# Attention over 16 sequences: the first weighted values of each half step in one piece, the output copy one exponential later, and another spacing of the projections

## The chip, the cores and the metric

One core of a Trainium2 chip runs the whole program. The metric is the device time of one execution in microseconds (us). Five engines work side by side and wait for each other on semaphores: TensorE (PE, matrix products; PEld is its weight load), VectorE (DVE), ScalarE (ACT), GpSimd (POOL) and SyncE (SP), which here issues every transfer.

## What is computed

Sixteen sequences of 1024 tokens with 256 channels are normalised; an attention with 16 heads of 16 channels (four heads share one key and value group) and a gated feed-forward net are computed from the same normalised input, and the product of the two is added to the input:

```python
xn = _layernorm(x, axis=-1)
s = _L0_attn_ref(xn, Wq, Wk, Wv, Wo)       # q, k, v; softmax(q k^T / 4) v; @ Wo
g = _silu(_L0_ffn_ref(xn, w_gate, w_up, w_down))
x = x + s * g
```

## The kernel before

A first stage (`project`) computes q, k, v and the gate of all tokens and leaves them in memory. The second stage (`attend`), three quarters of the time, is what the change touches.

**Steps.** For each sequence (batch `b`) there are eight half steps: four groups of heads, two halves of 512 queries. A half step has eight steps (`kt` from 0 to 7), one for each tile of 128 keys; `s` counts the 64 steps of a batch. In a step, PE makes the scores of four heads (`scores`, j = 0 to 3, line 898): one product of 128 keys by 512 queries each. ACT takes the exponential of each (line 1005) into `probs`. Two steps later (`LAG = 2`) PE multiplies these with the values (`weighted_values`, line 911): four heads side by side, 32 output rows each, and in two parts of 256 queries: part 0 after the second score of a step, part 1 at the end of the step. They add up over the eight key tiles in one PSUM bank, `O_BANK`. When the eighth is in, ACT copies that bank to `o_sum` (`copy_outputs`, line 980), SP sends it away, and the bank may be started anew; the first values of the next half step wait for the copy (`o_copied`).

**Maxima.** The exponentials need the maximum of each row of scores beforehand. So PE also makes the scores of the half step two further on (`max_scores`, line 123, two products for each unit, two units a step), and DVE reduces each unit of 128 by 1024 to its negated maximum (line 152). The units go round two double banks (`ring_free`). Once a half step, at the end of step kt = 2 (`TURN_KT`), PE turns the finished maxima (`turn_max`, line 921), ACT reads them (`max_turned`, line 989), POOL splits them and SP sends them into the rows of `q_stack`.

**Banks.** The scores, the turned maxima and the output projections take three PSUM banks in turn (`S_BANKS = 3`, numbered by `S_USE`). Use number n may be written when use n - 3 has been read:

```python
pe.wait_ge(s_read, use + 1 - S_BANKS + read0)
```

**Projections.** While batch b is attended to, the outputs of batch b - 1 are multiplied with Wo: eight products of two matmuls (`project`, line 930), each at the end of a step that `PROJECT` names, ahead of part 1 of the values. ACT reads each (line 996), POOL applies the gate and adds the input. POOL makes their operand in `normalise` (line 1063) at s = 2 and s = 12.

Every engine works its list in the order in which it is written; nothing is reordered by a scheduler. On PE a step reads: score 0, two maximum products, score 1, values part 0, score 2, two maximum products, score 3, the turn or a projection where there is one, values part 1.

Of the kernel before, what the change touches and what calls it, by code (L numbers as in the profile page):

```python
# [27 lines left out]
BANK = 512  # L28
# [672 lines left out]
def attend(nc, psum, ident, maxima, x, w_o, gate_in, outputs, inverses, out, batches):  # L701
# [10 lines left out]
    KT, HALVES, QT, UNITS = maxima.KT, maxima.HALVES, maxima.QT, maxima.UNITS  # L712
# [5 lines left out]
    LAG = 2  # L718
# [11 lines left out]


    TURN_KT = 2
    PROJECT = {5 + 3 * n: (n // QT, n % QT) for n in range(KT)}

    def has_maxima(b, hs):

# [10 lines left out]
    for b in range(batches):  # L747
        for s in range(SLOTS):
            for j in range(PER_GROUP):
                S_USE[b, s, j] = len(S_USE)  # L750
            if turns_maxima(b, s):
                S_USE[b, s, "turn"] = len(S_USE)
            if b and s in PROJECT:
                S_USE[b, s, "project"] = len(S_USE)
# [3 lines left out]
    with ExitStack() as ctx:  # L758
# [3 lines left out]
        def sem(name):  # L762
            return ctx.enter_context(nc.semaphore(name))
# [21 lines left out]
        av_done = sem("av_done")  # L785
# [101 lines left out]
        @block.tensor  # L887
        def _(pe):
            pe.sem_inc(av_done, av0)

            def scores(b, s, j):

                g, half, kt = s // KT // HALVES, s // KT % HALVES, s % KT
                use = S_USE[b, s, j]
                rows = slice(j % 2 * maxima.TILE, j % 2 * maxima.TILE + ROWS)

                pe.wait_ge(s_read, use + 1 - S_BANKS + read0)
                pe.matmul(psum[:, use % S_BANKS], maxima.k_stack[rows, g, kt * P:(kt + 1) * P],  # L898
                          maxima.q_stack[rows, g, half, HEAD_AT[j]],
                          start=True, stop=True).then_inc(s_filled, 1)  # L900

            def weighted_values(b, s, part):

                kt, g = s % KT, s // KT // HALVES
                queries = slice(part * BANK // 2, (part + 1) * BANK // 2)
                if part == 0:
                    pe.wait_ge(s_read, S_USE[b, s, PER_GROUP - 1] + 1 + read0)
                if kt == 0 and part == 0:
                    pe.wait_ge(o_copied, HALF_STEPS * b + s // KT + copied0)
                for j in range(PER_GROUP):  # L910
                    ins = pe.matmul(psum[32 * j:32 * j + 32, O_BANK, queries], maxima.v_ones[:, g, kt],  # L911
                                    probs[:, kt % NR, HEAD_AT[j], queries],
                                    start=(kt == 0 and part == 0), stop=(kt == KT - 1), skip_group_check=True)
                ins.then_inc(av_done, 1)

            def turn_max(b, s):

                step, use = HALF_STEPS * b + s // KT + 1, S_USE[b, s, "turn"]
                pe.wait_ge(s_read, use + 1 - S_BANKS + read0)
                pe.wait_ge(maxima.ring_free, max_use(0, KT * (step - HALVES + 1), 0) + maxima.RING0)  # L920
                pe.transpose(psum[0:UNITS, use % S_BANKS, 0:P], maxima.minus_max[:, step % HALVES],  # L921
                             ident[:]).then_inc(s_filled, 1)

            def project(b, hq, t, use):

                pe.wait_ge(s_read, use + 1 - S_BANKS + read0)
                if t == 0:
                    pe.wait_ge(norm_done, HALVES * b + hq + 1 + norm0)
                for k in range(2):
                    ins = pe.matmul(psum[:, use % S_BANKS, 0:dim], o_norm_t[:, hq, k, t * P:(t + 1) * P], wo[:, k],  # L930
                                    start=(k == 0), stop=(k == 1))
                ins.then_inc(s_filled, 1)

            def late_values(b, s, part):

                if s >= LAG:
                    weighted_values(b, s - LAG, part)
                elif b:
                    weighted_values(b - 1, s - LAG + SLOTS, part)

            pe.wait_ge(wo_in, 16)
            pe.wait_ge(maxima.ones_done, 2)
            for b in range(batches):
                for s in range(SLOTS):
                    hs, kt = s // KT, s % KT
                    g, half = hs // HALVES, hs % HALVES
                    next_g = (g + 1) % GROUPS
                    if kt == 0:
                        pe.wait_ge(maxima.max_in[half], 2 * MAX_ROWS * 16 * (GROUPS * b + g + 1) + maxima.MAX_IN0)
                        if half == 0 and has_maxima(b, hs):  # L950
                            pe.wait_ge(maxima.loaded[next_g], 16 * maxima.LOADS * (b + 1 + (g + 1) // GROUPS))
                    for j in range(PER_GROUP):
                        scores(b, s, j)
                        if j % 2 == 0 and has_maxima(b, hs):
                            use = max_use(b, s, j // 2)
                            maxima.max_scores(pe, next_g, half, 2 * kt + j // 2, use, use)
                        if j == 1:
                            late_values(b, s, 0)
                    if turns_maxima(b, s):
                        turn_max(b, s)  # L960
                    if b and s in PROJECT:
                        project(b - 1, *PROJECT[s], S_USE[b, s, "project"])
                    late_values(b, s, 1)
            for s in range(SLOTS - LAG, SLOTS):
                for part in range(2):
                    weighted_values(batches - 1, s, part)
            for n in range(KT):
                project(batches - 1, n // QT, n % QT, S_USE[batches, n, "project"])

        @block.scalar  # L970
        def _(act):
            act.sem_inc(s_read, read0)
            act.sem_inc(o_copied, copied0)

            def copy_outputs(b, hs):

                g, half = hs // HALVES, hs % HALVES
                act.wait_ge(av_done, 2 * (SLOTS * b + KT * (hs + 1)) + av0)
                act.wait_ge(o_sent[half], 16 * (GROUPS * b + g) + o_sent0)
                nc.scalar.copy(o_sum[:, half], psum[:, O_BANK]).then_inc(o_copied, 1)  # L980

            def read_maxima(b, s):

                step, use = HALF_STEPS * b + s // KT + 1, S_USE[b, s, "turn"]
                half, turned = step % HALVES, psum[0:UNITS, use % S_BANKS, 0:P]
                act.wait_ge(s_filled, use + 1)
                if HALF_STEPS * b + s // KT:
                    act.wait_ge(max_split, HALF_STEPS * b + s // KT)
                nc.scalar.activation(max_turned[:, half], turned, ACT.Copy, scale=1.0 / maxima.MAX_UNIT).then_inc(s_read, 1)  # L989

            def read_projection(b, tile, use):

                act.wait_ge(s_filled, use + 1)
                if tile == 0:
                    act.wait_ge(stored, 16 * b + stored0)
                nc.scalar.copy(y_b[:, tile], psum[:, use % S_BANKS, 0:dim]).then_inc(s_read, 1)  # L996

            for b in range(batches):
                for s in range(SLOTS):
                    hs, kt = s // KT, s % KT  # L1000
                    act.wait_ge(av_done, 2 * (SLOTS * b + s - NR + 1) + av0)
                    for j in range(PER_GROUP):
                        use = S_USE[b, s, j]
                        act.wait_ge(s_filled, use + 1)  # L1004
                        nc.scalar.activation(probs[:, kt % NR, j], psum[:, use % S_BANKS],  # L1005
                                             ACT.Exp, scale=SCORE_SCALE).then_inc(s_read, 1)
                        if kt == LAG - 1 and j == 3:
                            if hs:
                                copy_outputs(b, hs - 1)
                            elif b:  # L1010
                                copy_outputs(b - 1, HALF_STEPS - 1)
                    if turns_maxima(b, s):
                        read_maxima(b, s)
                    if b and s in PROJECT:
                        hq, t = PROJECT[s]
                        read_projection(b - 1, QT * hq + t, S_USE[b, s, "project"])
            copy_outputs(batches - 1, HALF_STEPS - 1)
            for n in range(KT):
                read_projection(batches - 1, n, S_USE[batches, n, "project"])
# [25 lines left out]
        def _(pool):  # L1045
# [28 lines left out]
            for b in range(batches):  # L1074
                for s in range(SLOTS):
# [4 lines left out]
                    if b and s == 12:  # L1080
                        normalise(b - 1, 1)
                    if b and s in PROJECT:
                        hq, t = PROJECT[s]
# [55 lines left out]
```

## Time and profile before

| | us |
|---|---|
| median of three runs (3308.21 to 3312.71) | 3309.15 |
| profiled execution, its own time | 3308.9 |
| span of its profile, first to last instruction | 3307.1 |
| PE busy in the span | 3187.4 |
| DVE busy | 2777.6 |
| ACT busy | 2591.3 |
| POOL busy | 697.7 |

Busy times are sums over stages with different limits, and a matmul's end is modelled, so PE's share says that PE always had something in flight, not that it worked at its peak. What a step costs is read from the distance between the starts of like instructions.

### The profile page before, as it was taken

What the parts mean: (1) busy time and instruction counts of PE and PEld (TensorE: products, weight loads), DVE (VectorE), ACT (ScalarE), POOL (GpSimd) and SP (SyncE); (2) the same over time, 40 slices, a digit from 0 to 9 for tenths busy, and PEclk for the clock granted to TensorE, in tenths of its full rate; (3) what the DMA queues carried; (4) which work ended last, traced back from release to release, by engine and by line L of the source; (5) the groups of instructions that cost most, each with busy time, mean ns of one, the idle gap of its engine ahead of it and who ended that gap; (6) DMA issues with size and microseconds to landing.
All of it is one profiled execution on the core that took longest, in us unless ns stands there. A gap on an engine that the chain in (4) does not pass through costs nothing.

```text
span 3307.1 us, 74850 instructions
## 1 busy us (share of the span) xinstructions
PE 3187.4 (96%) x29379; PEld 1101.2 (33%) x29379; DVE 2777.6 (84%) x2999; ACT 2591.3 (78%) x5025; POOL 697.7 (21%) x903
## 2 busy tenths in 40 slices
PE   7999999997999999999999999999999999999997
PEld 3555555551222222222222222222222222222222
DVE  5555555559999999999999999999999999999992
ACT  2443444335989898989899999999998989898986
POOL 3544454440020202020101111110102020202012
PEclk9999999997999999999999999999999999999999
DMA  3223222331232222323242322222233222232311
GB/s 95 86 82 89 76 82 86 88 93 30 72 73 82 67 85 60 95 54 96 53 106 58 99 78 68 78 70 79 70 87 67 86 62 85 60 95 53 103 56 65
DMA packets 323493, 253.64 MB, mean 77 GB/s; under 512 B 126848, under 2 KB 283776, under 8 KB 323200
## 3 DMA queue, kind: packets, MB, share of 16 engines
q1 hardware_dynamic: 323200, 249.56, 27.7%
q8 instruction: 205, 3.36, 0.4%
q14 instruction: 88, 0.72, 0.1%
HBM read 155.06 MB, written 93.32 MB: 75 GB/s over the span
## 4 chain that ended last, share of the span: by engine, by line
PE 59%; ACT 15%; issue 2%; DMA 0%; POOL 0%; ACTq 0%; DVE 0%; POOLq 0%; SPq 0%
PE psum L911 29%; PE psum L898 16%; ACT probs L1005 13%; PE psum L123 10%; PE psum L930 4%; ACT o_sum L980 2%; PE psum L921 1%; DMA inv_wide<-inverses 0%; ACTq L1004 0%; DMA inverses<-inv_b 0%; POOL y_b L1070 0%; DMA wo<-w_o 0%; DVE minus_max L152 0%; POOL o_norm_t L1063 0%; POOL y_b L1072 0%
## 5 line engine op out<-in xcount | busy, mean ns | idle before, releaser
L152 DVE TENSOR_REDUCE minus_max<-psum 128x1 f32<-128x1024 f32 x2048 | 2351.6, 1216 | 143.7 <-PE psum L123 116.1
L1005 ACT ACTIVATE probs<-psum 128x512 f32<-128x512 f32 x4096 | 2194.0, 597 | 193.4 <-PE psum L898 121.9
L911 PE MATMUL psum<-probs,v_ones 128*32 128x256 f32 x16384 | 1309.2, 391 | 50.3 <-ACT o_sum L980 50.3
L898 PE MATMUL psum<-q_stack,k_stack 50*128 50x512 f16 x4096 | 1249.7, 383 | 4.9 <-DMA wo<-w_o 4.8
L123 PE MATMUL psum<-k_stack,q_stack 48*128 48x512 f16 x4096 | 1224.4, 385 | 15.7 <-DVE minus_max L152 14.5
L911 PEld LDWEIGHTS psum<-probs,v_ones 128*32 128x32 f32 x16384 | 326.5, 108 | 849.1 <-issue 428.2
L898 PEld LDWEIGHTS psum<-q_stack,k_stack 50*128 50x128 f16 x4096 | 251.8, 93 | 866.9 <-ACT probs L1005 739.4
L1054 POOL CAST max_parts<-max_turned 16x128 f16<-16x128 f32 x127 | 35.5, 280 | 1645.1 <-ACT max_turned L989 1645.1
L442 DVE SCALAR_TENSOR_TENSOR h_t<-psum,silu_gate 128x512 f32<-128x512 f32 x192 | 132.8, 692 | 224.0 <-ACT silu_gate L673 224.0
L564 PE MATMUL psum<-xn_high,w_half 128*128 128x512 f16 x768 | 292.3, 381 | 8.8 <-issue 8.8
L564 PE MATMUL psum<-xn_low,w_half 128*128 128x512 f16 x768 | 292.1, 380 | 0.0
L496 POOL TENSOR_TENSOR h_low<-h_t,h_high 128x512 f16<-128x512 f32 x192 | 222.2, 1157 | 292.6 <-DVE h_high L445 292.6
L673 ACT ACTIVATE silu_gate<-psum 128x512 f32<-128x512 f32 x192 | 114.6, 597 | 197.5 <-PE psum L564 195.8
L123 PEld LDWEIGHTS psum<-k_stack,q_stack 48*128 48x128 f16 x4096 | 218.4, 94 | 33.0 <-DVE minus_max L152 30.2
L1070 POOL TENSOR_TENSOR y_b<-y_b,gate_b 128x256 f32<-128x256 f32 x128 | 92.7, 724 | 508.3 <-ACT y_b L996 508.1
L564 PE MATMUL psum<-w_half,h_high 128*128 128x256 f16 x768 | 171.6, 273 | 1.3 <-POOL h_low L496 1.3
L564 PE MATMUL psum<-w_half,h_low 128*128 128x256 f16 x768 | 171.3, 273 | 0.0
L930 PE MATMUL psum<-wo,o_norm_t 128*128 128x256 f32 x512 | 146.2, 411 | 15.8 <-POOL o_norm_t L1063 11.9
L690 ACT ACTIVATE gate_t<-psum 128x512 f32<-128x512 f32 x64 | 38.2, 597 | 142.6 <-PE psum L564 142.6
L541 PE MATMUL psum<-xn_t,wq 128*128 128x512 f32 x256 | 117.0, 600 | 4.2 <-DVE wk L433 4.2
L660 ACT CAST parts<-psum 128x512 f16<-128x512 f32 (+1 forms) x96 | 49.4, 514 | 89.5 <-PE psum L541 75.4
L445 DVE CAST h_high<-h_t 128x512 f16<-128x512 f32 x192 | 110.0, 573 | 6.5
(76 smaller groups left out, 1469.7 us busy)
## 6 DMA issues: line engine op xcount, KB each, us to landing
q_stack<-q_parts SPq DMA_DIRECT2D x768, 64.0 KB, 2.6
outputs<-o_sum SPq DMA_DIRECT2D x128, 256.0 KB, 2.0
x_t<-x SPq DMA_DIRECT2D x32, 512.0 KB, 4.4
q_parts<-parts SPq DMA_DIRECT2D x64, 256.0 KB, 2.1
gate_rows<-gate_t SPq DMA_DIRECT2D x32, 512.0 KB, 3.2
x_b<-x SPq DMA_DIRECT2D x16, 1024.0 KB, 7.7
gate_b<-gate_rows SPq DMA_DIRECT2D x16, 1024.0 KB, 10.4
o_b<-outputs SPq DMA_DIRECT2D x64, 256.0 KB
```

The lines of the kernel that those rows point to most:

```text
L123: ins = pe.matmul(self.psum[:, self.ring_bank(at) + tile], self.q_stack[rows, g, half, j, queries], self.k_stack[rows, g, tile * BANK:(til ...
L152: self.nc.vector.tensor_reduce(self.minus_max[:, half, unit:unit + 1], self.psum[:, bank:bank + 2].rearrange("p a n -> p (a n)"), AX.X, AL ...
L442: nc.vector.scalar_tensor_tensor(h_t[:, m], psum[:, 5 + 2 * (m % 2)], H_SCALE / XN_SCALE, silu_gate[:, m % 2], ALU.mult, ALU.mult).then_in ...
L445: nc.vector.tensor_copy(h_high[:, m], h_t[:, m]).then_inc(h_high_done, 1)
L496: nc.gpsimd.tensor_tensor(h_low[:, m], h_t[:, m], h_high[:, m], ALU.subtract).then_inc(h_low_done, 1)
L541: ins = pe.matmul(psum[:, bank], wq[:, k, r * P:(r + 1) * P], xn_t[:, sub, k], start=(k == 0), stop=(k == KD - 1))
L564: ins = pe.matmul(out, lhs, rhs, start=(n == 0), stop=(n == len(products) - 1))
L673: nc.scalar.activation(silu_gate[:, m % 2], psum[:, 4 + 2 * (m % 2)], ACT.Silu, scale=WEIGHT_SCALE / XN_SCALE).then_inc(silu_done, 1)
L898: pe.matmul(psum[:, use % S_BANKS], maxima.k_stack[rows, g, kt * P:(kt + 1) * P], maxima.q_stack[rows, g, half, HEAD_AT[j]], start=True, s ...
L911: ins = pe.matmul(psum[32 * j:32 * j + 32, O_BANK, queries], maxima.v_ones[:, g, kt], probs[:, kt % NR, HEAD_AT[j], queries], start=(kt == ...
L930: ins = pe.matmul(psum[:, use % S_BANKS, 0:dim], o_norm_t[:, hq, k, t * P:(t + 1) * P], wo[:, k], start=(k == 0), stop=(k == 1))
L1005: nc.scalar.activation(probs[:, kt % NR, j], psum[:, use % S_BANKS], ACT.Exp, scale=SCORE_SCALE).then_inc(s_read, 1)
```

## The change

Four things are written differently.

- In the first key tile of a half step (kt == 0) the values are no longer made in two parts. At the place of part 0 nothing is issued; at the end of the step the four heads follow with all 512 queries, and `av_done` is raised by two at once. Because of the lag this takes place in step kt = 2 of the half step, behind the turn.
- The wait for `o_copied` goes with them, to the end of that step.
- ACT copies the outputs of the half step before not behind the last exponential of step kt = 1, but behind the first exponential of step kt = 2.
- The projections stand at s = 4, 7, 12, 15, 20, 23, 28, 31 in place of 5, 8, 11, 14, 17, 20, 23, 26.

```diff
-    PROJECT = {5 + 3 * n: (n // QT, n % QT) for n in range(KT)}
+    PROJECT = {KT * (n // 2) + (4, 7)[n % 2]: (n // QT, n % QT) for n in range(KT)}
...
             def weighted_values(b, s, part):
 
                 kt, g = s % KT, s // KT // HALVES
-                queries = slice(part * BANK // 2, (part + 1) * BANK // 2)
-                if part == 0:
+                if kt == 0 and part == 0:
+                    return
+                queries = slice(0 if kt == 0 else part * BANK // 2, (part + 1) * BANK // 2)
+                if kt == 0 or part == 0:
                     pe.wait_ge(s_read, S_USE[b, s, PER_GROUP - 1] + 1 + read0)
-                if kt == 0 and part == 0:
+                if kt == 0:
                     pe.wait_ge(o_copied, HALF_STEPS * b + s // KT + copied0)
                 for j in range(PER_GROUP):
                     ins = pe.matmul(psum[32 * j:32 * j + 32, O_BANK, queries], maxima.v_ones[:, g, kt],
                                     probs[:, kt % NR, HEAD_AT[j], queries],
-                                    start=(kt == 0 and part == 0), stop=(kt == KT - 1), skip_group_check=True)
-                ins.then_inc(av_done, 1)
+                                    start=(kt == 0), stop=(kt == KT - 1), skip_group_check=True)
+                ins.then_inc(av_done, 2 if kt == 0 else 1)
...
-                        if kt == LAG - 1 and j == 3:
+                        if kt == LAG and j == 0:
                             if hs:
                                 copy_outputs(b, hs - 1)
                             elif b:
```

On PE, step kt = 2 before, from its score 0 to score 0 of step 3 (L898 scores, L123 maximum products, L911 values, L921 the turn):

```order
L898 MATMUL psum<-q_stack,k_stack 128x512 [waits s_read]
L123 MATMUL psum<-k_stack,q_stack 128x512 [waits ring_free]
L123 MATMUL psum<-k_stack,q_stack 128x512
L898 MATMUL psum<-q_stack,k_stack 128x512 [waits s_read]
L911 MATMUL psum<-probs,v_ones 32x256 [waits o_copied,s_read]
L911 MATMUL psum<-probs,v_ones 32x256 x3
L898 MATMUL psum<-q_stack,k_stack 128x512 [waits s_read]
L123 MATMUL psum<-k_stack,q_stack 128x512 [waits ring_free]
L123 MATMUL psum<-k_stack,q_stack 128x512
L898 MATMUL psum<-q_stack,k_stack 128x512 [waits s_read]
L921 MATMUL psum<-ident,minus_max 16x128 [waits ring_free,s_read]
L911 MATMUL psum<-probs,v_ones 32x256 x4
```

And the same step of the changed kernel, where later lines stand two further down (L913 values, L923 the turn):

```order
L898 MATMUL psum<-q_stack,k_stack 128x512 [waits s_read]
L123 MATMUL psum<-k_stack,q_stack 128x512 [waits ring_free]
L123 MATMUL psum<-k_stack,q_stack 128x512
L898 MATMUL psum<-q_stack,k_stack 128x512 [waits s_read] x2
L123 MATMUL psum<-k_stack,q_stack 128x512 [waits ring_free]
L123 MATMUL psum<-k_stack,q_stack 128x512
L898 MATMUL psum<-q_stack,k_stack 128x512 [waits s_read]
L923 MATMUL psum<-ident,minus_max 16x128 [waits ring_free,s_read]
L913 MATMUL psum<-probs,v_ones 32x512 [waits o_copied,s_read]
L913 MATMUL psum<-probs,v_ones 32x512 x3
```

The four scores and the turn now follow each other with no values between, and all values of the first key tile stand last.

On ACT, from the exponentials of step kt = 1 to those of step kt = 3 before (L1005 exponentials, L980 the output copy, L989 the turned maxima):

```order
L1005 ACTIVATE probs<-psum 128x512 [waits s_filled,av_done]
L1005 ACTIVATE probs<-psum 128x512 [waits s_filled] x3
L980 COPY o_sum<-psum 128x512 [waits o_sent1,av_done]
L1005 ACTIVATE probs<-psum 128x512 [waits s_filled,av_done]
L1005 ACTIVATE probs<-psum 128x512 [waits s_filled] x3
L989 ACTIVATE max_turned<-psum 16x128 [waits max_split,s_filled]
```

And in the changed kernel (L1007, L982, L991 are the same three):

```order
L1007 ACTIVATE probs<-psum 128x512 [waits s_filled,av_done]
L1007 ACTIVATE probs<-psum 128x512 [waits s_filled] x3
L1007 ACTIVATE probs<-psum 128x512 [waits s_filled,av_done]
L982 COPY o_sum<-psum 128x512 [waits o_sent1,av_done]
L1007 ACTIVATE probs<-psum 128x512 [waits s_filled] x3
L991 ACTIVATE max_turned<-psum 16x128 [waits max_split,s_filled]
```

The copy has moved from ahead of the first exponential of step 2 to between the first and the second.

## Rows read from the trace of the kernel before

**Rows 1.** The page's first lines: span, then busy us of each engine.

```profile
span 3307.1 us, 74850 instructions
PE 3187.4 (96%) x29379; PEld 1101.2 (33%) x29379; DVE 2777.6 (84%) x2999; ACT 2591.3 (78%) x5025; POOL 697.7 (21%) x903
```

**Rows 2.** Waits: engine, line, waited for: us in total, times, longest.

```profile
PE psum L911 <- ACT o_sum L980: 50.3, 127, 0.7
```

**Rows 3.** Timeline of ACT over one half step: start, us, instruction, count, [idle before].

```profile
1504.31 0.59 ACT L980 COPY o_sum<-psum 128x512 f32<-128x512 f32 x1
1504.78 2.35 ACT L1005 ACTIVATE probs<-psum 128x512 f32<-128x512 f32 x4
...
1507.42 15.47 ACT L1005 ACTIVATE probs<-psum 128x512 f32<-128x512 f32 x28 [0.16 <-PE psum L898]
1522.77 0.59 ACT L980 COPY o_sum<-psum 128x512 f32<-128x512 f32 x1
```

**Rows 4.** Timeline of PE over step kt = 2 of that half step.

```profile
1504.03 0.39 PE L898 MATMUL psum<-q_stack,k_stack 50*128 50x512 f16 x1
...
1505.05 0.64 PE L911 MATMUL psum<-probs,v_ones 128*32 128x256 f32 x8 [0.41 <-ACT o_sum L980]
...
1506.16 0.28 PE L921 MATMUL psum<-ident,minus_max 128*16 128x128 f32 x1
...
1506.36 0.64 PE L911 MATMUL psum<-probs,v_ones 128*32 128x256 f32 x8
...
1506.94 0.39 PE L898 MATMUL psum<-q_stack,k_stack 50*128 50x512 f16 x1
```

**Rows 5.** Timeline of PE in an ordinary step (the last row half its group).

```profile
1509.18 0.39 PE L898 MATMUL psum<-q_stack,k_stack 50*128 50x512 f16 x1
...
1509.41 0.38 PE L898 MATMUL psum<-q_stack,k_stack 50*128 50x512 f16 x1
1509.72 0.64 PE L911 MATMUL psum<-probs,v_ones 128*32 128x256 f32 x8
1510.29 0.39 PE L898 MATMUL psum<-q_stack,k_stack 50*128 50x512 f16 x1
...
1510.83 0.42 PE L911 MATMUL psum<-probs,v_ones 128*32 128x256 f32 x4
```

**Rows 6.** Timeline of ACT in narrow windows: single exponentials of steps 1, 2, 3.

```profile
1503.83 0.59 ACT L1005 ACTIVATE probs<-psum 128x512 f32<-128x512 f32 x1
...
1505.26 0.63 ACT L1005 ACTIVATE probs<-psum 128x512 f32<-128x512 f32 x1
...
1507.42 0.60 ACT L1005 ACTIVATE probs<-psum 128x512 f32<-128x512 f32 x1 [0.16 <-PE psum L898]
```

**Rows 7.** Timelines of ACT and PE where a projection waits for an exponential.

```profile
1624.42 0.60 ACT L1005 ACTIVATE probs<-psum 128x512 f32<-128x512 f32 x1
...
1625.07 1.13 PE L930 MATMUL psum<-wo,o_norm_t 128*128 128x256 f32 x4 [0.26 <-ACT probs L1005]
```

**Rows 8.** Timeline of DVE: one reduction at step 2, then fifteen behind it.

```profile
1503.84 1.22 DVE L152 TENSOR_REDUCE minus_max<-psum 128x1 f32<-128x1024 f32 x1
...
1507.58 17.06 DVE L152 TENSOR_REDUCE minus_max<-psum 128x1 f32<-128x1024 f32 x15
```

**Rows 9.** Timeline of PE: first score of a projection's step, and of the next.

```profile
1574.80 0.39 PE L898 MATMUL psum<-q_stack,k_stack 50*128 50x512 f16 x1
...
1578.08 0.39 PE L898 MATMUL psum<-q_stack,k_stack 50*128 50x512 f16 x1
```

**Rows 10.** Timeline of ACT: output copies; four half steps lie between the last two.

```profile
1384.57 0.59 ACT L980 COPY o_sum<-psum 128x512 f32<-128x512 f32 x1
...
1403.33 0.59 ACT L980 COPY o_sum<-psum 128x512 f32<-128x512 f32 x1
...
1485.85 0.59 ACT L980 COPY o_sum<-psum 128x512 f32<-128x512 f32 x1
```

**Rows 11.** Timeline of POOL: the operand of the first projections of a batch.

```profile
1407.09 2.35 POOL L1063 TENSOR_TENSOR o_norm_t<-o_b,inv_wide 128x1024 f32<-128x1024 f32 x1
```

## Prediction

> **What bounds the kernel now.** I read the page first. PE, DVE and ACT are all busy for most of the span [rows 1], so the page does not say which of them is the limit; it has to be read from the pace of like instructions. In an ordinary step PE makes two scores, two maximum products and one part of the values in 1510.29 - 1509.18 = 1.11 us, twice a step, so a step is 2.22 us [rows 5]. DVE, when it works without a pause, takes (17.06 - 1.22)/14 = 1.13 us for a unit [rows 8], so two units in 2.26 us: a little slower than PE, and its lag grows over a half step. ACT starts a second exponential 0.47 to 0.48 us after the first where nothing holds it (0.48 from the last exponential of step 1 to the copy, 0.47 from the copy to the next exponential) [rows 3, 6]: 4 x 0.48 = 1.92 us a step, so ACT has some 0.3 us a step to spare and waits for PE at each pair.
>
> Then the place of the change. A half step lasts 1522.77 - 1504.31 = 18.46 us [rows 3]; seven steps of 2.22 make 15.54, so step kt = 2 lasts 2.92, and PE's rows have it as 1506.94 - 1504.03 = 2.91 us [rows 4]. Of the 0.69 above an ordinary step the turn takes 1506.36 - 1506.16 = 0.20 and the rest is the first values standing still until the copy is done: 0.41 us idle in that row [rows 4], 127 times, 50.3 us in all [rows 2]. DVE needs 16 x 1.13 = 18.10 of the 18.46 us, so it catches up in that pause.
>
> The change moves the wait of 0.41 us to the end of the step. What has to be found is whether anything else now holds PE in that step.
>
> **Step kt = 2 of the changed kernel, part by part.** Time 0 is the start of score 0 on PE.
>
> The turn takes a bank like a score. Its use number is that of score 3 plus one, so the use three before it, whose reading it waits for, is score 1 of the same step. And the first exponential is now followed by the copy, so score 1 is read behind the copy. The chain is:
>
> - Score 0 to its exponential at the start of a step: 1507.42 - 1506.94 = 0.48 [rows 4, 6].
> - First exponential to the copy, as now from the last exponential of step 1: 1504.31 - 1503.83 = 0.48 [rows 3, 6]. The values of the half step before end ahead of score 0 on PE, so the copy itself waits for nothing.
> - Copy to the second exponential, as now to the first: 1504.78 - 1504.31 = 0.47 [rows 3].
> - The exponential: 0.63 for those just behind a copy [rows 6].
> - Its end to PE's start: 1624.42 + 0.60 to 1625.07 is 0.05 [rows 7].
>
> The turn starts at 0.48 + 0.48 + 0.47 + 0.63 + 0.05 = 2.11. Before it started at 1506.16 - 1504.03 = 2.13 [rows 4]. So although PE has no values ahead of it, the turn is no earlier. The scores ahead of it have time to spare: score 2 needs the last exponential of step 1, which ends 0.39 after time 0; the second maximum product needs the reduction of the unit before, which ends at 1503.84 + 1.22 = 1505.06, at 1.03 [rows 4, 8], so score 3, one score later (1509.41 - 1509.18 = 0.23 [rows 5]), starts near 1.3 and is done by 1.7. Both hide behind the 2.11.
>
> Behind the turn (0.20 [rows 4]) stand all the values, where half of them stood. One half takes 1506.94 - 1506.36 = 0.58 until the next score [rows 4]. It consists of two passes of four matmuls; the second pass adds 0.64 - 0.42 = 0.22 us for 256 queries [rows 5]. With 512 queries each pass is 0.22 longer: 0.58 + 0.44 = 1.02. The copy is over at 0.96 + 0.59 = 1.55 [rows 3] and no longer holds them.
>
> The next step starts at 2.11 + 0.20 + 1.02 = 3.33 against 2.91: **+0.42 us a half step**. The work of part 0, which used to lie beside the exponentials behind the copy, now comes after everything. Queued behind the values on PE are the scores of step 3, and ACT waits for those: the second half of the exponentials is done (the fourth starts near 1.43 + 2 x 0.48 = 2.4) and the maxima are read at about 2.9, both before 3.33 + 0.48. So nothing covers the 0.42. Half steps with both a copy and a turn: 126. 126 x 0.42 = 53 us.
>
> On what is known only by bounds: the values in one piece were never run. Four passes of 0.22 with nothing else are 0.88, two halves 1.16. The second exponential may take 0.60 as elsewhere [rows 6]; and PE may start 0.15 behind it, as the values now do behind the copy (1504.31 + 0.59 to 1505.05 [rows 3, 4]). The step is then from 2.08 + 0.20 + 0.88 = 3.16 to 2.21 + 0.20 + 1.16 = 3.57, the addition from 0.25 to 0.66. I take 0.42: the middle terms are rows of this very place.
>
> For the exponentials' pace there is also a figure in the Trainium skill, page "ScalarE: Activation LUTs", section on what a table load costs: an activation with immediate scale and bias takes 186 ns and 0.833 ns an element, and two in a row overlap by some 93 ns, by which 512 elements follow each other after 520 ns. The trace has 470 to 480 ns here. By the page the chain would be about 0.07 longer and the sum some 9 us higher; the row is used.
>
> **The projections.** One in an ordinary place makes its step 1578.08 - 1574.80 = 3.28 us, 1.06 above 2.22 [rows 9]. In a batch they add 82.52 (1485.85 - 1403.33) - 4 x 18.46 = 8.68 for eight [rows 3, 10]: eight at 1.06 are 8.48, and the rest is that two stand badly, at s = 17 (just ahead of a copy) and s = 26 (behind a turn, where PE idles 0.26 us [rows 7]). None of the new places, kt = 4 and 7, touches a copy or a turn: -0.20 us a batch, 15 batches, -3 us; bounds 0 and -3. The first one moves from s = 5 to s = 4 and needs POOL's product, over at 1407.09 + 2.35 = 1409.44 [rows 11]. Step 2 of that half step starts 0.28 before its copy of 1403.33, so that is 6.4 us after its score 0; the new projection is due at 3.33 + 2.22 + some 1.65 = 7.2. It is covered by 0.8 us; if POOL came 1 us later it would cost 15 x 0.2 = 3 us.
>
> One half step a batch is longer for another reason, 1403.33 - 1384.57 = 18.76 [rows 10]: DVE inverts the sums there. The 0.30 above the others is made before step 2 and stays. SP's order is the same; its sends of outputs start about 0.7 us later, and the next maxima, behind them on its queue, are wanted only six steps on.
>
> **Sum.** 53 - 3 = +50 us on the profiled 3308.9 us: 3359. The median of the runs is 0.25 us above that execution, so the two need no correction. From the bounds: 126 x 0.25 - 3 = +29, 3338; 126 x 0.66 + 0 = +83, 3392.
>
> **The rivals.** A change within 0.2% (6.6 us) is what a measurement of this kernel can tell from none.
>
> *The pause simply goes (faster).* If the turn had not to wait for the second exponential, PE would need three pair distances of 0.23, then 0.31 from score 3 to the turn [rows 5], 0.20 and 1.02: 2.22 in place of 2.91, -0.69. In the 60 half steps with projections all of it would count, -41; elsewhere DVE's 18.10 is the floor, -0.36 in 50 half steps, -18; none in those of 18.76. With the projections -62: 3247. For it speaks that 50 us of named waiting leave PE; against it that the bank rule puts the copy between PE and its turn. It decides at a turn that starts by 2.91 - 1.02 - 0.20 = 1.69; the chain has 2.11. Even a copy that cost ACT nothing gives 1.64, -0.05, in all 3300. A rule speaks for this rival: the Trainium skill, page "TensorEngine Tiling (Array Packing)", section "Key Properties", says that changing the tiling mode drains PE, and the change takes out two such changes a half step. The rows agree that it costs something, 0.31 from a score to the values against 0.23 from score to score. But what it saves lies in time in which PE waits for ACT.
>
> *The wait only changes its place.* The turn waits about as long as the values did, and the longer values are paid by the two changes of mode: within 0.05 us a half step, 3302 to 3312. Against it: the turn starts as before, and 0.44 us of passes behind it have nowhere to go.
>
> *The wait spreads (slower still).* If the second maximum product had to wait one reduction more, 1.13 us, score 3 would start at 2.4, the turn at 2.75, and the step would be 3.97: +1.06, in all +131, 3440. DVE's ring asks for the unit before the last only, so I give it little.
>
> **Chances.** The chain as forecast, slower by 29 to 83 us: 0.83. Slower still: 0.06. Unchanged: 0.03. Faster, between 3247 and 3300: 0.08. The predicted time is that of the chain, 3359; the range is its own bounds, 3338 to 3392, which leave out no more than 2 in 10. Faster by over 0.2%: 0.08; within it: 0.03; slower: 0.89.
>
> **What the profile of the changed kernel would show.** The wait of the values for the copy (127 times, 50.3 us) is gone; in its place the turn, and it alone, waits for an exponential, some 0.4 us each time (2.11 less the end of score 3's product), 126 times. Half steps without projections last 18.88 us. The values of 512 queries take 1.02 us up to the next score. Each projection adds 1.06. DVE idles 0.4 us more in each half step. I am wrong if the turn starts before 1.7 us, if the values in one piece are well under 1 us, or if some engine other than ACT holds PE in step 2.

## Result and the profile after

The changed kernel takes 3357.22 us (median of four executions) against 3310.07 us of the kernel before on the same chip: ratio 1.0142, interval 1.0127 to 1.0156, slower. One of the four was slow (3839.52 us, at a granted clock of 0.78 against 0.99 in the others) and is left out of the ratio. The forecast was 3359. The profiled execution took 3356.98 us, and its span is 47.6 us longer than before [rows 1]:

```profile
span 3354.7 us, 72802 instructions
PE 3207.0 (96%) x28355; PEld 1084.9 (32%) x28355; DVE 2765.3 (82%) x2999; ACT 2585.8 (77%) x5025; POOL 696.9 (21%) x903
```

PE has 1024 matmuls fewer, since 1024 of the pieces are now 512 queries wide, and is busy longer all the same. In the waits of PE (us in total, times, longest), the one for the copy [rows 2] is gone, the turn has one of the same size, and a wait for DVE ahead of a maximum product, 14.5 us in all before, has grown, which the forecast did not name:

```profile
PE psum L923 <- ACT probs L1007: 53.9, 126, 0.6
...
PE psum L123 <- DVE minus_max L152: 39.4, 104, 1.1
...
PE psum L913 <- ACT o_sum L982: 0.2, 1, 0.2
```

PE over step kt = 2 of a half step without a projection, from score 0 to score 0 of step 3 (to be read beside [rows 4]):

```profile
1519.67 0.39 PE L898 MATMUL psum<-q_stack,k_stack 50*128 50x512 f16 x1
...
1519.90 0.61 PE L898 MATMUL psum<-q_stack,k_stack 50*128 50x512 f16 x2
1520.78 0.39 PE L123 MATMUL psum<-k_stack,q_stack 48*128 48x512 f16 x2 [0.26 <-DVE minus_max L152]
1521.00 0.38 PE L898 MATMUL psum<-q_stack,k_stack 50*128 50x512 f16 x1
1521.79 0.28 PE L923 MATMUL psum<-ident,minus_max 128*16 128x128 f32 x1 [0.41 <-ACT probs L1007]
1521.99 1.07 PE L913 MATMUL psum<-probs,v_ones 128*32 128x512 f32 x8
1522.99 0.39 PE L898 MATMUL psum<-q_stack,k_stack 50*128 50x512 f16 x1
```

The step takes 1522.99 - 1519.67 = 3.32 us in place of 2.91. The turn starts 2.12 after score 0, as it did before (2.13), though no values stand ahead of it any more; the values behind it take 1.00 us instead of 0.58. ACT over the same time, and to the next copy (beside [rows 3]; the first row is a narrow window with the first exponential alone):

```profile
1520.16 0.60 ACT L1007 ACTIVATE probs<-psum 128x512 f32<-128x512 f32 x1
...
1520.65 0.58 ACT L982 COPY o_sum<-psum 128x512 f32<-128x512 f32 x1
1521.12 1.60 ACT L1007 ACTIVATE probs<-psum 128x512 f32<-128x512 f32 x3
1522.56 0.25 ACT L991 ACTIVATE max_turned<-psum 16x128 f32<-16x128 f32 x1
1523.47 16.12 ACT L1007 ACTIVATE probs<-psum 128x512 f32<-128x512 f32 x29 [0.67 <-PE psum L898]
1539.49 0.58 ACT L982 COPY o_sum<-psum 128x512 f32<-128x512 f32 x1
```

The copy stands between the first and the second exponential, and ACT, which had 0.16 us idle behind the turned maxima, now has 0.67: it waits for the scores of step 3, which wait for the values. A half step is 1539.49 - 1520.65 = 18.84 us. With the two projections it is 1619.45 - 1598.48 = 20.97 (beside [rows 10]):

```profile
1598.48 0.58 ACT L982 COPY o_sum<-psum 128x512 f32<-128x512 f32 x1
...
1619.45 0.58 ACT L982 COPY o_sum<-psum 128x512 f32<-128x512 f32 x1
```

### The profile page after: what moved, and what is told of

Read it like the earlier page. It is cut to its first block, busy times and chain, and to the rows that moved or that the text cites. A ratio compares the mean times of both kernels' runs of the same rounds, so it can differ in the third digit from the quotient of the medians.

```text
span 3354.7 us, 72802 instructions
## 1 busy us (share of the span) xinstructions
PE 3207.0 (96%) x28355; PEld 1084.9 (32%) x28355; DVE 2765.3 (82%) x2999; ACT 2585.8 (77%) x5025; POOL 696.9 (21%) x903
## 4 chain that ended last, share of the span: by engine, by line
PE 68%; ACT 6%; issue 2%; DMA 0%; POOL 0%; DVE 0%; ACTq 0%; POOLq 0%; SPq 0%
PE psum L913 34%; PE psum L898 18%; PE psum L123 11%; PE psum L932 4%; ACT probs L1007 3%; ACT o_sum L982 2%; PE psum L923 1%; DMA inv_wide<-inverses 0%; DMA inverses<-inv_b 0%; DMA wo<-w_o 0%; ACTq L1006 0%; DVE minus_max L152 0%; POOL o_norm_t L1065 0%; DMA sum_b<-outputs 0%; POOL y_b L1072 0%
## 5 line engine op out<-in xcount | busy, mean ns | idle before, releaser
L1007 ACT ACTIVATE probs<-psum 128x512 f32<-128x512 f32 x4096 | 2192.0, 597 | 261.3 <-PE psum L898 197.7
L913 PE MATMUL psum<-probs,v_ones 128*32 128x256 f32 (+1 forms) x15360 | 1282.8, 406 | 0.2 <-ACT o_sum L982 0.2
L898 PE MATMUL psum<-q_stack,k_stack 50*128 50x512 f16 x4096 | 1247.6, 383 | 5.3 <-DMA wo<-w_o 4.8
L123 PE MATMUL psum<-k_stack,q_stack 48*128 48x512 f16 x4096 | 1196.0, 386 | 45.2 <-DVE minus_max L152 39.4
L913 PEld LDWEIGHTS psum<-probs,v_ones 128*32 128x32 f32 x15360 | 302.7, 108 | 757.5 <-issue 472.0
L898 PEld LDWEIGHTS psum<-q_stack,k_stack 50*128 50x128 f16 x4096 | 253.7, 93 | 899.9 <-ACT probs L1007 700.0
L123 PEld LDWEIGHTS psum<-k_stack,q_stack 48*128 48x128 f16 x4096 | 217.0, 94 | 102.5 <-DVE minus_max L152 97.9
```

The source lines that it names most:

```text
L123: ins = pe.matmul(self.psum[:, self.ring_bank(at) + tile], self.q_stack[rows, g, half, j, queries], self.k_stack[rows, g, tile * BANK:(til ...
```

## The experiments

The theory: what the change costs lies on ACT's order. The bank of the turn is the one of score 1, so whatever ACT does between the first and the second exponential holds the turn, and the values behind it on PE. Rivals: undivided values cost by themselves; a late copy costs by itself; the new places of the projections matter. The first three runs each make one part of the change alone. The next two move one group of instructions of the changed kernel. The last three go on from the kernel before and put other work of PE into the wait for the copy. Each ratio is to the kernel before on the same chip.

| kernel | median us | ratio to before, interval | plain half step us |
|---|---|---|---|
| the change | 3357.22 | 1.0142 (1.0127 to 1.0156) | 18.84 |
| projections alone | 3306.25 | 0.9991 (0.9982 to 1.0) | 18.46 |
| copy later alone | 3403.53 | 1.0284 (1.0269 to 1.03) | 19.14 |
| undivided values alone | 3338.97 | 1.0086 (1.0071 to 1.0102) | 18.65 |
| the change, values ahead of the turn | 3306.51 | 0.999 (0.9981 to 1.0) | 18.43 |
| the change, copy behind the second exponential | 3338.69 | 1.0084 (1.0067 to 1.0101) | 18.71 |
| before, a projection ahead of the first values, the transfers later | 3369.52 | 1.0173 (1.0156 to 1.019) | 19.04 (with it) |
| before with the new projections, the turn ahead of the first values | 3292.35 | 0.9944 (0.9927 to 0.996) | 18.34 |
| both of these, with the transfers moved | 3265.21 | 0.9864 (0.9847 to 0.988) | 18.34; 19.04 with a projection |

### The projections alone

```diff
-    PROJECT = {5 + 3 * n: (n // QT, n % QT) for n in range(KT)}
+    PROJECT = {KT * (n // 2) + (4, 7)[n % 2]: (n // QT, n % QT) for n in range(KT)}
```

> The kernel before with the new table of projections alone (s = 4, 7, 12, 15, 20, 23, 28, 31). By the prediction's term: half steps 1 to 4 of a batch last 20.58 us each (18.46 + 2 x 1.06) in place of 20.58, 21.49, 20.61 and 19.82, so 3 us less in all: a profiled time of about 3306. Rival: if the new places cost something by themselves (POOL's operand not there at s = 4, or two projections in one half step holding DVE's ring), these half steps are longer than 20.7 us and the time is 3309 or more.

Measured 3306.25 us. The first four half steps of a batch are 20.58 us each, by the distance of the copies:

```profile
1558.26 0.59 ACT L980 COPY o_sum<-psum 128x512 f32<-128x512 f32 x1
...
1578.84 0.59 ACT L980 COPY o_sum<-psum 128x512 f32<-128x512 f32 x1
...
1640.59 0.59 ACT L980 COPY o_sum<-psum 128x512 f32<-128x512 f32 x1
```

(1640.59 - 1558.26)/4 = 20.58. So this part gains the 3 us, at the edge of what timing can tell but plain in the trace.

### The copy later, alone

```diff
-                        if kt == LAG - 1 and j == 3:
+                        if kt == LAG and j == 0:
```

> The kernel before with only the copy moved behind the first exponential of step 2; the values stay in two halves, the projections where they were. Theory (ACT's order sets what PE waits for): the copy starts 0.96 us after score 0, ends at 1.55, and the first half of the values, in the middle of the step, starts at 1.70 in place of 1.02; the step is 2.91 + 0.68 = 3.59 us, a half step 19.14, the whole about 3309 + 86 = 3395, slower than the full change. Rival (the loss of the change comes from the values in one piece, the copy's place is neutral): 18.5 us and 3309 to 3315.

Measured 3403.53 us. PE in step 2:

```profile
1531.37 0.39 PE L898 MATMUL psum<-q_stack,k_stack 50*128 50x512 f16 x1
...
1533.08 0.64 PE L911 MATMUL psum<-probs,v_ones 128*32 128x256 f32 x8 [1.09 <-ACT o_sum L980]
...
1534.96 0.39 PE L898 MATMUL psum<-q_stack,k_stack 50*128 50x512 f16 x1
```

The first values start 1.71 after score 0, the step is 3.59 us, the half step 19.14, all as the theory had it. The 8 us more than 3395 have other causes, two of which the trace shows: the second stage began 2.5 us later in this execution (first score at 780.38 against 777.89), and in three batches the granted clock fell behind step 2 of a half step in which PE had waited 1.09 us for the copy and then 0.26 for an exponential ahead of a projection. One stretch ahead of the fall and one at the lower clock, in one of the three; the columns are busy us of PE, PEld, DVE, ACT, POOL (with the instructions), granted clock, share and GB/s of DMA:

```profile
2605.00:2631.30 26.30, 23.85 (x233) 7.33 (x231) 21.65 (x20) 22.13 (x44) 5.06 (x8) 1.00 0.23 61
2631.40:2634.60 3.20, 3.20 (x16) 1.19 (x15) 0.59 (x1) 0.74 (x3) 1.57 (x4) 0.50 0.00 1
```

At 0.50 (1.2 GHz) the projection there took 1.96 us in place of 1.13. These three half steps were 1.6 to 1.7 us longer than the same ones of the other batches, 5 us in all.

### The undivided values, alone

The edit is `weighted_values` of the change, with the copy and `PROJECT` of before.

> The kernel before with only the first values in one piece at the end of step 2; copy and projections where they were. Theory: the second exponential runs from 1.24 to 1.87 as before, the turn follows at 1.92, the values at 2.12, one piece of 1.00: the step is 3.12 us, 0.21 above 2.91, and the whole about 3309 + 26 = 3335. Rival (the length of the late piece alone makes the loss, whatever stands ahead of the turn): the step is 3.3 us and the whole about 3357. Second rival (without the wait for the copy in the middle PE gains): 2.7 us, 3285.

Measured 3338.97 us.

```profile
1532.62 0.39 PE L898 MATMUL psum<-q_stack,k_stack 50*128 50x512 f16 x1
...
1534.55 0.28 PE L923 MATMUL psum<-ident,minus_max 128*16 128x128 f32 x1
1534.75 1.06 PE L913 MATMUL psum<-probs,v_ones 128*32 128x512 f32 x8
1535.75 0.39 PE L898 MATMUL psum<-q_stack,k_stack 50*128 50x512 f16 x1
```

The turn starts at 1.93 and the step lasts 3.13. The undivided values at the end lose some 30 us even with the early copy; the copy behind the first exponential puts off the turn by another 0.19 (2.12), and 126 x 0.19 = 24 us with it. Of the 4 us above 3335, most is in one of the four half steps with projections: it grew by 0.43 us a batch (20.61 to 21.04), the other three by 0.18 to 0.20. Why is open.

### The undivided values ahead of the turn

```diff
+                    if kt == LAG:
+                        late_values(b, s, 1)
                     if turns_maxima(b, s):
                         turn_max(b, s)
                     if b and s in PROJECT:
                         project(b - 1, *PROJECT[s], S_USE[b, s, "project"])
-                    late_values(b, s, 1)
+                    if kt != LAG:
+                        late_values(b, s, 1)
```

> The changed kernel with the undivided values ahead of the turn in place of behind it (copy and projections as in the changed kernel). Theory (PE loses because the turn, waiting at 2.11 us for the exponential behind the copy, holds the values up): the values now start when the copy is over, at about 1.70, end in the turn at 2.70, and the next step starts at 2.90 to 2.97: 18.43 to 18.5 us a half step, the whole 3305 to 3314, nearly all of the loss gone with the same work. Rival (the late undivided values cost by themselves, the turn's wait is only where it shows): 18.8 us a half step and about 3357.

Measured 3306.51 us, no different from the projections alone:

```profile
1521.45 0.39 PE L898 MATMUL psum<-q_stack,k_stack 50*128 50x512 f16 x1
...
1523.15 1.07 PE L913 MATMUL psum<-probs,v_ones 128*32 128x512 f32 x8
1524.15 0.28 PE L923 MATMUL psum<-ident,minus_max 128*16 128x128 f32 x1
1524.36 0.39 PE L898 MATMUL psum<-q_stack,k_stack 50*128 50x512 f16 x1
```

The same instructions with two groups exchanged: the values start at 1.70, when the copy is over, the turn at 2.70 finds its bank long read, and the step is 2.91. Made alone, the later copy costs 94 us and the undivided values 30, as the two runs above show; in this order both together cost nothing. The 50 us come from the turn that stands, waiting, ahead of the values.

### The copy behind the second exponential

```diff
-                        if kt == LAG and j == 0:
+                        if kt == LAG and j == 1:
```

> The changed kernel with the copy one exponential later still, behind the second of step 2. Theory: the second exponential no longer has the copy ahead of it and is over at 1.58 us, so the turn starts where PE comes to it, near 1.65, without a wait; the copy runs from 1.46 to 2.05 and the values, behind the turn at 1.85, now wait for the copy until 2.19 and end at 3.19 in place of 3.32. A half step 18.71, the whole about 3357 - 16 = 3341, although the copy is later than in any kernel so far; the wait for an exponential ahead of the turn is gone and one for the copy of some 0.3 us is back. Rival (it is the copy's lateness as such that costs): slower than 3357.

Measured 3338.69 us, 19 us faster than the change, although the copy comes later.

```profile
1530.56 0.39 PE L898 MATMUL psum<-q_stack,k_stack 50*128 50x512 f16 x1
...
1532.20 0.28 PE L923 MATMUL psum<-ident,minus_max 128*16 128x128 f32 x1
1532.75 1.06 PE L913 MATMUL psum<-probs,v_ones 128*32 128x512 f32 x8 [0.28 <-ACT o_sum L982]
1533.75 0.39 PE L898 MATMUL psum<-q_stack,k_stack 50*128 50x512 f16 x1
```

The turn goes at 1.64 without a wait, the wait for the copy is back at 0.28, the step is 3.19. So the loss does not simply grow with the lateness of the copy; what is left of it here is the values' wait for the copy.

### PE work ahead of the first values: a projection

Seven of eight projections go into the middle of step 2, where PE waits for the copy; the eighth stands at the end of step 5 of half step 2. The order of the banks and ACT's reading follow (not shown), and the store and the loads of a batch move to half step 1 of the next (not shown).

```diff
-    PROJECT = {5 + 3 * n: (n // QT, n % QT) for n in range(KT)}
+    PROJECT = {KT + TURN_KT: (0, 0), KT + 5: (0, 1)}
+    PROJECT |= {KT * n + TURN_KT: (n // QT, n % QT) for n in range(2, KT)}
+    PROJECT_J = {s: 1 if s % KT == TURN_KT else 3 for s in PROJECT}
...
+                        if b and s in PROJECT and j == PROJECT_J[s]:
+                            project(b - 1, *PROJECT[s], S_USE[b, s, "project"])
                         if j == 1:
                             late_values(b, s, 0)
```

> The kernel before with seven of the eight projections put into step 2 of half steps 2 to 8, between the second score and the first values, so that 1.06 us of PE work lies where PE waited 0.41 for the copy (the eighth at the end of step 5 of half step 2; the store and the loads of a batch move to half step 1 of the next). Theory (the loss of either kernel is PE work in the wrong order around the copy): step 2 with a projection lasts 0.54 + 1.06 + 0.57 + 0.23 + 0.31 + 0.20 + 0.57 = 3.48 us in place of 2.91 + 1.06 = 3.97; a half step 19.02; a batch 7 x 19.02 + 18.46 + 1.06 = 152.7 in place of 156.7, the whole about 3309 - 60 = 3249. Rival (the banks: turn or scores now wait for ACT's reading of the projection): step 2 stays near 3.9 and the time near 3305. Second rival (the later loads hold POOL and the sends of the maxima): half steps 1 and 2 of a batch lengthen by microseconds.

Measured 3369.52 us: the half steps with a projection were 19.04 us, as expected, but the first half step of 14 batches took 26.4 to 29.5 us where 20.1 was counted, 103 of the 120 us above the 3249 expected. That is the size of the second rival, by another way than it named: the store of the batch before is issued so late that ACT's first copy into `y_b` waits for it, 14 times, 75.1 us in all:

```profile
ACT y_b L1004 <- DMA out<-y_b: 75.1, 14, 6.3
```

PE stands behind it for 4.0 to 5.5 us each time, and its granted clock falls late in each such wait or as it ends, and stays low for some 3 to 10 us; here a stretch ahead of the fall in one batch, and the one at the lower clock (columns as above):

```profile
1585.00:1596.00 11.00, 9.36 (x90) 2.68 (x88) 10.01 (x10) 7.87 (x15) 0.00 (x0) 1.00 0.74 159
1596.80:1603.20 6.40, 4.53 (x29) 0.96 (x33) 1.38 (x2) 3.15 (x8) 0.69 (x2) 0.50 1.06 361
```

### PE work ahead of the first values: the turn

On the kernel before, with the new table of projections. The turn's bank number and ACT's reading of the maxima move with it (not shown), so that PE and ACT go through the banks in one order.

```diff
+                        if turns_maxima(b, s) and j == 1:
+                            turn_max(b, s)
                         if j == 1:
                             late_values(b, s, 0)
-                    if turns_maxima(b, s):
-                        turn_max(b, s)
```

> The kernel before with the new table of projections, and the turn put into the middle of step 2, ahead of the first half of the values, where PE waits for the copy. Theory: 0.20 us of PE work moves under the wait; then score 3 needs the second exponential (1.87 + 0.05), 0.10 after its place, and the step is 2.80 in place of 2.91; a half step 18.35, the whole 3306 - 14 = 3292. Rival (DVE's 18.10 and the banks give nothing back): 3306.

Measured 3292.35 us, faster than before by 0.56%.

```profile
1519.92 0.39 PE L898 MATMUL psum<-q_stack,k_stack 50*128 50x512 f16 x1
...
1520.45 0.28 PE L921 MATMUL psum<-ident,minus_max 128*16 128x128 f32 x1
1520.94 0.64 PE L911 MATMUL psum<-probs,v_ones 128*32 128x256 f32 x8 [0.21 <-ACT o_sum L980]
...
1522.73 0.39 PE L898 MATMUL psum<-q_stack,k_stack 50*128 50x512 f16 x1
```

The turn lies in the pause, of which 0.21 us is left, and the step is 2.81.

### Both, with the transfers moved

The projection ahead of the values as above; the turn ahead of them where there is no projection; the store, and the loads of `x_b` and `gate_b`, in half step 8 of their batch, behind the maxima.

> The projections of step 2 as in the run before this one, with two mends: the store and the loads of a batch are issued in half step 8 of the same batch, right behind the maxima, so that the first projection of the next batch finds y_b stored and the gate loaded; and in step 2 of half steps without a projection there the turn stands ahead of the first values. Theory (the 6 to 11 us too much in half step 1 to 2 of each batch came from the store issued too late, as the wait of the copy into y_b for the transfer shows; the rest was as computed): half steps 19.04 with a projection, 18.34 without, 19.34 where the sums are inverted; a batch 6 x 19.04 + 19.34 + 18.34 + 1.06 = 153.0 in place of 156.7, the whole about 3309 - 56 = 3253, faster than every kernel here. Rival (the transfers in half step 8 hold the inverses and the next maxima): half step 1 of a batch lengthens by a microsecond or more, 3270 or above.

Measured 3265.21 us, the fastest kernel here, 1.4% below before, and 12 us above what was expected.

```profile
1565.96 0.59 ACT L988 COPY o_sum<-psum 128x512 f32<-128x512 f32 x1
...
1586.44 0.59 ACT L988 COPY o_sum<-psum 128x512 f32<-128x512 f32 x1
...
1605.47 0.59 ACT L988 COPY o_sum<-psum 128x512 f32<-128x512 f32 x1
...
1624.51 0.59 ACT L988 COPY o_sum<-psum 128x512 f32<-128x512 f32 x1
```

Half steps with one projection are 19.03 to 19.04 us, but the one with two is 20.48 where 19.04 + 1.06 = 20.10 was counted: 0.38 x 15 = 6 us, from what is open. And the end of the program is longer: from the last copy to the last instruction it is 3264.6 - 3228.8 = 35.8 us, before 3307.1 - 3278.1 = 29.0. Together they are about the 12 us. The trace shows where the end loses: SP sends the last outputs 4.4 us after their copy (0.6 before), as it first waits for the inverses of the sums; these stand behind the moved store and loads in its list and landed after 8.4 us instead of 3.4, and the outputs after 5.3 us instead of 2.0. That the moved transfers slowed them was not tested.

## Why the prediction held, and where its sizes were off

**The chain through ACT** was the cause. It had the turn at 2.11, measured 2.12; the links are there one by one: first exponential 0.49 after score 0 (1520.16), copy 0.49 later, second exponential 0.47 later, which lasts 0.62, and the turn 0.05 behind its end. It is shown by the two kernels that move one thing out of the chain: the values ahead of the turn (the loss gone), and the copy behind the second exponential (the wait at the turn gone).

ACT thus starts its next instruction 0.47 to 0.49 us after the one before. By the figures of the Trainium skill (page "ScalarE: Activation LUTs", section "What ACT_TABLE_LOAD costs") an estimate for two activations of 512 elements in a row is 520 ns; this trace does not agree, and the measurement decides.

**The values in one piece** took 1.00, forecast 1.02, inside the bounds of 0.88 and 1.16. Two halves take 1.16, so the piece saves 0.16 us of PE. The Trainium skill's rule that a change of tiling mode drains PE (page "TensorEngine Tiling (Array Packing)", section "Key Properties") fits the sign of that, though no run separates the drain from the rest of the 0.16. The kernel loses all the same, since the whole 1.00 now stands behind the turn, where 0.58 stood.

**The term a half step** was mis-sized: +0.42 forecast, +0.38 measured (18.84 against 18.46). Step 2 itself grew by 0.41, and step 3 gives most of the remaining 0.03 back (2.22 in place of 2.24). In the half step with the inversion it was +0.43, which I had taken to be the same as the others. The projections gave 4 x 18.84 + 8.48 for four half steps (20.96 each), the 1.06 a piece of the forecast. A batch is 159.6 us, 2.9 above 156.7; the first batch, without projections, is 3.1 longer. From the first output copy to the last the program grew by 45.1 us, which is about 126 x 0.38 less the 3 of the projections. The other 2.5 of the 47.6 us are in no term of the forecast: the first copy starts 3.2 us later (806.95 against 803.75), of which 0.7 is a later start of the second stage (778.61 against 777.89) and 0.7 the new place of the copy, and what follows the last copy is 0.7 shorter. So it is partly luck that 3359 lies within 2 us of the median: the term was 5 us too large, and half of that came back from outside it.

**The sign that came up.** The forecast named as a sign of being wrong that some engine other than ACT holds PE in step 2. DVE does: PE waits 0.26 us for it ahead of the second maximum product, which starts at 1.11 (1520.78 - 1519.67), where the forecast had 1.03 and named no wait. It is covered, as the forecast had said of this product: score 3 is at 1.33, over at 1.71, and the turn at 2.12. And it is not the cause, as the kernel with the values ahead of the turn has the same wait and lost nothing:

```profile
PE psum L123 <- DVE minus_max L152: 40.1, 104, 1.1
```

**The rivals.** "The pause simply goes" would have needed a turn by 1.69. The kernel with the copy behind the second exponential had it at 1.64 and still lost 28 us, since the copy then came too late for the values: the rival had priced the freed turn without the next wait in line. What the pause is worth shows in the last two kernels: filling it with the turn gives 14 us (3306 to 3292), with the projections, the transfers moved, 27 more.

## What to carry to other kernels

When a wait is moved, write down for the instruction ahead of the new place what its buffer waits for, by the rotation of the buffers, and who on the reading engine now stands between: a copy of 0.6 us put between two reads held a transpose that nobody had touched. Work that stood beside a wait and is moved behind it is paid in full, even where the work itself becomes shorter. If a wait can't be shortened, look for other work of the same engine that can stand in it (the turn, then the projections), and check when the transfers behind that work are issued.

## What the runs showed of the hardware that was not expected

The granted clock matters in places of this kernel that I had not looked at. In the kernel before it falls to 0.50 (1.2 GHz) at 748 us, towards the end of the first stage; PE had been busy for 3.8 us from 740 to 745 us and for 1.8 us from 745 to 750. It is still there when the second stage begins at 778 us, after PE has idled 4.8 us for the load of `wo`, and stays to 789 us, though PE is busy all the time from 785 on. In the changed kernel it is low from 746 to 794 us. What these 5 us more cost was not separated from the later first copy. The rows are of the changed kernel:

```profile
780.00:785.00 5.00, 4.95 (x20) 0.98 (x17) 5.00 (x5) 4.75 (x10) 0.00 (x0) 0.50 0.00 0
785.00:794.00 9.00, 9.00 (x50) 1.43 (x49) 5.23 (x5) 4.37 (x9) 0.70 (x2) 0.50 0.16 44
795.00:805.00 10.00, 10.00 (x110) 2.46 (x108) 10.00 (x10) 9.46 (x19) 0.00 (x0) 1.00 0.27 58
```

And a step with waits of 1.09 and 0.26 us was followed by the lower clock in three of fifteen batches (the copy later alone). In the kernel before, the same step has waits of 0.41 and 0.26 us [rows 4, 7], and no stretch between 789 and 3281 us is at the lower clock.
